# LSTM and FP4 feed-forward stage: quantizing steps, GpSimd products and input matmuls in another order

## The edit

Inside each step of the second stage:

- VectorE does x's steps 5 and 6 directly behind h of half 0, then the low part of h of half 0, h's step 6, and x's low part. All of these now stand ahead of silu. The waits of `quant_h` are split by the operation that needs them.
- ScalarE takes x's magnitude ahead of the high part of half 0, and x's copy ahead of the gate's sigmoid.
- GpSimd takes x's product first. The high product of h waits for x's low part, and the low product of h waits for the LSTM output of half 1.
- TensorE does the bias and half of the next tile's input products (one of two chunks) ahead of the transpose of h of half 1, and the other chunk behind it.
- SyncE issues x's transposes ahead of those of h.

```diff
@@ SyncE @@
-                for a, ready in enumerate(("hq_hi", "hq_lo")):
-                    ...
             if t2:
                 hold(sp, s["xq_lo"], t2.count(), "b_passed")
                 ...
+            if t4:
+                for a, ready in enumerate(("hq_hi", "hq_lo")):
+                    ...
@@ GpSimd @@
+            if t2:
+                pool.wait_ge(s["quant_x"], t2.count(Fp4.STEPS, Fp4.STEPS))
+                after(pool, s["xq_lo"], t2.count(back=1))
+                pool.tensor_tensor(blocks(xq, D), blocks(fp4_x.value, D), spread(fp4_x.scale, D),
+                                   ALU.mult).then_inc(s["xq_ready"], 1)
             if t4:
                 pool.wait_ge(s["quant_h"], t4.count(2, Fp4.STEPS))
+                after(pool, s["hq_hi"], t4.count(back=1))
+                after(pool, s["hq_lo"], t4.count(back=1))
                 pool.tensor_tensor(h_coarse[:, :], fp4_h.scale[:, :], one_h[:, :], ALU.mult).then_inc(s["h_parts"], 1)
                 ...
                 pool.wait_ge(s["quant_h"], t4.count(Fp4.STEPS, Fp4.STEPS))
+                if t2:
+                    pool.wait_ge(s["xq_lo"], t2.count())
                 ...   # high product of h
-            if t2:
-                ...   # product of x
                 ...
+                if t1:
+                    pool.wait_ge(s["h_ready"], t1.count(2, 2))
                 ...   # low product of h
@@ TensorE @@
-        def lstm_products(t, e):
+        def lstm_products(t, e, chunks=range(C)):
...
             if t5:
                 down(t5)
+            if t1 and t1.b < NT - 1:
+                lstm_bias(Tile(None, t1.b + 1), 0)
+                lstm_products(Tile(None, t1.b + 1), 0, [0])
             if t1:
                 h_transpose(t1, 1)
             if t1 and t1.b < NT - 1:
-                lstm_input(Tile(None, t1.b + 1), 0)
+                lstm_products(Tile(None, t1.b + 1), 0, [1])
@@ ScalarE @@
                 lstm_tanh(t1, 0)
-                lstm_hi(t1, 0)
             if t2:
                 ...   # x's magnitude
+            if t1:
+                lstm_hi(t1, 0)
+            if t2:
+                ...   # x's copy, the high part
             if t3:
                 ...   # the gate's sigmoid
-            if t2:
-                ...   # x's copy, the high part
@@ VectorE @@
                 lstm_h(t1, 0)
+            if t2:
+                quant_x(t2, [5, 6])
+            if t1:
+                lstm_lo(t1, 0)
             if t4:
                 quant_h(t4, [6])
-            if t1:
-                lstm_lo(t1, 0)
-            if t2:
-                quant_x(t2, [5, 6])
+            if t2:
+                dve.wait_ge(s["xq_hi"], t2.count())
+                dve.tensor_tensor(xq_split[:, 1, :], xq[:, :], xq_split[:, 0, :], ALU.subtract).then_inc(s["xq_lo"], 1)
             if t3:
                 ...   # silu, then silu times up
             if t1:
                 lstm_cell(t1, 1)
-            if t2:
-                ...   # x's low part
-            if t1:
                 lstm_h(t1, 1)
             if t3:
                 dve.wait_ge(s["hid_ready"], t3.count())
-                after(dve, s["hq_lo"], t3.count(back=1))
                 quant_h(t3, [1])
             ...
             if t3:
-                quant_h(t3, range(2, 5))
+                after(dve, s["h_parts"], t3.count(2, 2, back=1))
+                quant_h(t3, [2, 3])
+                after(dve, s["hq_lo"], t3.count(back=1))
+                quant_h(t3, [4])
```

More of the change, by code:

```diff
@@ L593, in step @@
                     sp.dma_start(x1_res[64 * e:64 * e + 64, q, :], x1_steps[t4.number() * 2 + e]).then_inc(x1_loaded[q], 16)
-                for a, ready in enumerate(("hq_hi", "hq_lo")):
-                    hold(sp, s[ready], t4.count(), "b_passed")
-                    hold(sp, s["down_ps"], t4.count(back=2), "b_passed")
-                    sp.dma_start_transpose(hqT16[:, q, a], hq_split[:, a]).then_inc(hqT_in[a], 16)
             if t2:
@@ L603, in step @@
                                            xq_split[64 * c:64 * c + 64, :, :].rearrange("p a n -> p (a n)")).then_inc(xqT_in, 16)
+            if t4:
+                for a, ready in enumerate(("hq_hi", "hq_lo")):
+                    hold(sp, s[ready], t4.count(), "b_passed")
+                    hold(sp, s["down_ps"], t4.count(back=2), "b_passed")
+                    sp.dma_start_transpose(hqT16[:, q, a], hq_split[:, a]).then_inc(hqT_in[a], 16)
             if t5:
@@ L718, in step @@
         def step(tiles):
[L719 to L729, removed]
+            t1, t2, _, t4 = tiles
             if t2:
@@ L736, in step @@
             if t4:
+                pool.wait_ge(s["quant_h"], t4.count(2, Fp4.STEPS))
+                after(pool, s["hq_hi"], t4.count(back=1))
+                after(pool, s["hq_lo"], t4.count(back=1))
+                pool.tensor_tensor(h_coarse[:, :], fp4_h.scale[:, :], one_h[:, :], ALU.mult).then_inc(s["h_parts"], 1)
+                pool.wait_ge(s["h_parts"], t4.count(1, 2))
+                pool.tensor_tensor(h_fine[:, :], fp4_h.scale[:, :], h_coarse[:, :], ALU.subtract).then_inc(s["h_parts"], 1)
+                pool.wait_ge(s["quant_h"], t4.count(Fp4.STEPS, Fp4.STEPS))
+                if t2:
+                    pool.wait_ge(s["xq_lo"], t2.count())
+                after(pool, hqT_in[0], t4.count(per=16, nth=16, back=1))
+                pool.tensor_tensor(blocks(hq_split[:, 0], FF), blocks(fp4_h.value, FF), spread(h_coarse, FF),
+                                   ALU.mult).then_inc(s["hq_hi"], 1)
                 pool.wait_ge(s["h_parts"], t4.count(2, 2))
                 after(pool, hqT_in[1], t4.count(per=16, nth=16, back=1))
+                if t1:
+                    pool.wait_ge(s["h_ready"], t1.count(2, 2))
                 pool.tensor_tensor(blocks(hq_split[:, 1], FF), blocks(fp4_h.value, FF), spread(h_fine, FF),
@@ L911, in lstm_bias @@
                           skip_group_check=True)
-        def lstm_products(t, e):
+        def lstm_products(t, e, chunks=range(C)):
             at = t.number() * 2 + e
-            for c in range(C):
+            for c in chunks:
                 for m, a in parts3:
@@ L1197, in step @@
                 fp4_x.magnitude(act, D).then_inc(s["magnet_x"], 1)
+            if t1:
+                lstm_hi(t1, 0)
+            if t2:
+                act.wait_ge(s["xq_ready"], t2.count())
+                after(act, xqT_in, t2.count(per=32, nth=32, back=1))
+                act.copy(xq_split[:, 0, :], xq[:, :]).then_inc(s["xq_hi"], 1)
             if t3:
@@ L1201, in step @@
                 act.activation(gate_sig[:, :], wide[:, 0:FF], ACT.Sigmoid, scale=1.0 / W_G).then_inc(s["gate_sig_ready"], 1)
-            if t2:
-                act.wait_ge(s["xq_ready"], t2.count())
-                after(act, xqT_in, t2.count(per=32, nth=32, back=1))
-                act.copy(xq_split[:, 0, :], xq[:, :]).then_inc(s["xq_hi"], 1)
             if t1:
@@ L1531, in step @@
                 lstm_cell(t1, 1)
-            if t2:
-                dve.wait_ge(s["xq_hi"], t2.count())
-                dve.tensor_tensor(xq_split[:, 1, :], xq[:, :], xq_split[:, 0, :], ALU.subtract).then_inc(s["xq_lo"], 1)
-            if t1:
                 lstm_h(t1, 1)
```

## What the kernel has to compute

```python
def step(carry, xw_t):                     # LSTM, xw_t = x @ Wx + b
    prev_h, prev_c = carry
    a = xw_t + prev_h @ Wh
    i, f, o = sigmoid(a[:, :H]), sigmoid(a[:, H:2*H]), sigmoid(a[:, 2*H:3*H])
    g = tanh(a[:, 3*H:])
    next_c = f * prev_c + i * g
    return (o * tanh(next_c), next_c), o * tanh(next_c)

def fp4_quant_dequant(x):                  # blocks of 16 along the last dim
    scale = maximum(max(abs(xb)) / 6.0, 1e-12)
    idx = searchsorted(_MID, abs(xb / scale))
    return _GRID[idx] * sign(xb / scale) * scale

gate, up = fp4_linear(x, w_gate), fp4_linear(x, w_up)        # 256 -> 704
out = x1 + fp4_linear(silu(gate) * up, w_down)               # 704 -> 256
```

## Where the time went without the edit

| what | value |
|---|---|
| median of 3 runs | 967.97 us (966.38 to 970.36) |
| profiled execution, its own time | 968.21 us |
| span of the profile | 966.5 us |
| TensorE busy, whole span | 777.3 us (80%) |
| VectorE busy, whole span | 764.1 us (79%) |
| GpSimd busy, whole span | 430.2 us (45%) |
| transposes of h, half 1, of two steps in a row | start at 736.58 and 749.34 us |
| f*c product of half 0 (line 1466), at 741.19 us | 0.28 us |
| GpSimd's product of x (line 734), at 745.94 us | 0.62 us |
| input products of one half (line 919), at 749.84 us | 12 matmuls, 1.46 us |

### Its profile

The page is one execution under the profiler, slowest core; times in us unless marked ns, Lnnn a source line. Parts: engine busy times, 40 slices in busy tenths (PEclk is TensorE's granted clock), DMA queues, the critical chain, the costliest instruction groups (busy, mean ns, idle before and its releaser), DMA issues. The chain is left out here.

```text
span 966.5 us, 22997 instructions
## 1 busy us (share of the span) xinstructions
PE 777.3 (80%) x7494; PEld 476.9 (49%) x7494; DVE 764.1 (79%) x1805; ACT 410.2 (42%) x1081; POOL 430.2 (45%) x596
## 2 busy tenths in 40 slices
PE   3447667788877878888876789999999999999965
PEld 1124344455545545555543446555555555555533
DVE  6177878777788787777764589999999999999983
ACT  2054545455555565555543333333333333333320
POOL 0055766766676666666652023233323323233332
PEclk9558879789899899888899989999999999999997
DMA  5864545556666666566531013332322333332232
GB/s 118 190 161 93 108 91 111 108 126 129 127 131 132 126 130 134 127 131 124 117 78 33 6 39 67 61 66 60 64 63 58 67 58 66 64 65 62 63 66 65
DMA packets 262382, 89.04 MB, mean 92 GB/s; under 512 B 233265, under 2 KB 261297, under 8 KB 262324
## 3 DMA queue, kind: packets, MB, share of 16 engines
q1 hardware_dynamic: 262324, 88.25, 44.5%
HBM read 25.19 MB, written 8.47 MB: 35 GB/s over the span
## 5 line engine op out<-in xcount | busy, mean ns | idle before, releaser
L782 PE MATMUL bank<-gu,xqT 128*128 128x512 f16 (+1 forms) x576 | 127.4, 368 | 8.0 <-DMA xqT<-xq_split 8.0
L728 POOL TENSOR_TENSOR ffn_room<-prob,h_coarse 128x704 f16<-128x704 f32 x32 | 44.1, 1378 | 154.0 <-DVE prob L171 154.0
L919 PE MATMUL bank<-wx,x1T 128*64 128x512 f16 x768 | 97.9, 392 | 4.2 <-DMA x1T<-x_split 4.2
L930 PE MATMUL bank<-wh,h 128*64 128x512 f16 x768 | 94.4, 381 | 0.7 <-ACT h L1184 0.7
L782 PEld LDWEIGHTS bank<-gu,xqT 128*128 128x128 f16 x576 | 55.9, 102 | 67.8 <-issue 12.0
L650 POOL TENSOR_TENSOR prob<-prob,row_max 128x520 f32<-128x520 f32 x64 | 68.8, 1075 | 42.3 <-DVE row_max L1349 42.3
L919 PEld LDWEIGHTS bank<-wx,x1T 128*64 128x64 f16 x768 | 78.7, 202 | 14.9 <-DMA x1T<-x_split 4.7
L1008 PE MATMUL bank<-dn,hqT 128*128 128x256 f16 x576 | 69.9, 277 | 7.6 <-DMA hqT<-ffn_room 6.6
L657 POOL TENSOR_TENSOR p<-prob,p 128x512 f16<-128x512 f32 x64 | 71.7, 1120 | 6.4 <-ACT p L1087 4.9
L810 PE MATMUL bank<-attn,xT 128*64 128x256 f16 x768 | 70.9, 337 | 0.0
L1008 PEld LDWEIGHTS bank<-dn,hqT 128*128 128x128 f16 x576 | 54.7, 99 | 26.5 <-issue 18.3
(11 more groups left out here) (192 smaller groups left out, 1888.1 us busy)
## 6 DMA issues: line engine op xcount, KB each, us to landing
vimg_in<-image_values SPq DMA_DIRECT2D x32, 136.0 KB, 3.1
x_in<-in_x_columns SPq DMA_DIRECT2D x16, 256.0 KB, 2.9
x_res<-in_x SPq DMA_DIRECT2D x16, 256.0 KB, 2.8
x_rows<-x_rows_sb SPq DMA_DIRECT2D x32, 128.0 KB, 1.8
ffn_room<-x_rows SPq DMA_DIRECT2D x64, 64.0 KB, 2.2
out<-ffn_room SPq DMA_DIRECT2D x64, 64.0 KB, 2.0
add_mask<-in_mask_Bx1x1xS_ff SPq DMA_DIRECT2D x2, 512.0 KB, 7.4
qkT<-qk SPq DMA_TRANSPOSE x64, 4.2
```

Source lines behind the costliest of these rows:

```text
L728: pool.tensor_tensor(blocks(hq_split[:, 0], FF), blocks(fp4_h.value, FF), spread(h_coarse, FF), ALU.mult).then_inc(s["hq_hi"], 1)
L782: last = pe.matmul(dst, lhs(a, c), rhs(b, c), start=first and c == 0 and a == b, stop=c == C - 1 and (a, b) == parts3[-1], skip_group_chec ...
L919: last = pe.matmul(bank[e][B * h:B * h + B, :], x1T16[m][:, c, :, at], half_cols(wx16, a, c, h), start=False, stop=True, skip_group_check= ...
L930: last = pe.matmul(bank[e][B * h:B * h + B, :], h16[:, m, c, :], half_cols(wh16, a, c, h), start=False, stop=True, skip_group_check=True)
```

## Expected

TensorE and VectorE were both taken to set the pace, with TensorE's idle time capping the gain: 0.4 of 0.9 us a step, so 12.25 us, over some 34 full steps 13.5 us. Predicted 954.5 us, range 946 to 965 us.

## On the chip

Change in run time: +0.52%.

The kernel after takes 974.86 us (median of 20 runs, 971.31 to 979.54), the kernel before 969.21 us (median of 20 runs on the same chips). The ratio is 1.0052, with a 95% interval of 1.0036 to 1.0067: slower by half a per cent, where a gain of 1.4% was forecast.

The account below looks back on a forecast made before the run.

Parts of the forecast that it names:

- The step that failed: Second stage, TensorE: half the input products and the bias fill the wait before h's second transpose, 0.4 us gained a step.
- the wait of 0.49 us: TensorE's wait before h's second transpose, to take the bias and six of twelve input matmuls that took 1.46 us.
- 0.9 us idle a step: TensorE in the second stage: 11.75 us of work in a 12.7 us step, 0.4 us of the idle time gained.
- 34 full steps: Second stage: the number of full steps over which the gain a step was summed, to 13.5 us.
- VectorE's relief: VectorE, second stage: 1.45 us a step freed by moving GpSimd's products, about 0.5 us given back.
- two conflicts with GpSimd: VectorE beside GpSimd's products of h: 1.16 us lost in x's step 5 and 0.29 us in f*c.
- h's second half: LSTM output of half 1 in each second-stage step: to come some 0.5 us sooner, from VectorE's relief.
- The term of 0.5 us: VectorE time given back as GpSimd's x product (0.62 us) and two small h products meet h's step 6.
- The way to the other side that was named: GpSimd's products block h's step 6 and x's low part in turn, about 1.1 us; slower by over 0.5%: chance 0.07.

## Review

### Why the prediction was wrong

**The main cause.** A step of the second stage has two transposes of the LSTM's output h on TensorE, one for each half (time step) of a tile, and so two stretches, from the transpose of half 0 to that of half 1 and from there to the next half 0. Half of the next tile's input products, with the bias, 0.99 us on TensorE, were put ahead of the transpose of half 1. With this move alone, made in the kernel before, the time was 977.27 us (ratio 1.0069, 1.0044 to 1.0094). With the rest of the change and without this move it was 967.92 us (0.9975, 0.9954 to 0.9996). The full change has 974.86 us (1.0052). The move costs 0.40 us a step in the one case (12.74 to 13.13 us) and 0.42 us in the other (12.73 to 13.15 us).

**The step that failed.** The prediction took TensorE's idle time as the bound and said that half the input products would fill the wait of 0.49 us before the transpose, while what stays behind it still covers the copy of h: 0.4 us gained a step. Two things are wrong in it. First, 0.99 us of work was moved into a wait of 0.5 to 0.6 us, so the stretch that ends with this transpose grew from 6.58 and 6.69 us to 7.00 us, with TensorE busy for all of it. Second, the stretch that begins with it, from which the work was taken, did not get shorter. It was full on TensorE before (6.03 of 6.03 us), but VectorE was busy for 5.75 us of it too, in a chain that begins at the same transpose: copy of h on ScalarE, low part on VectorE, the output's residual, steps 2 to 4 of the rounding of the hidden row, its magnitude on ScalarE, its step 5 on VectorE, then f*c, the cell and h of half 0. This chain kept the stretch at 6.10 us, with TensorE now busy for 5.42 us of it. The products left behind the transpose did cover the copy of h for TensorE, as was said; they did not cover it for VectorE, whose list stands still at the low part until the transpose is made. TensorE's idle time went from one side of the transpose to the other, and the step grew by 0.4 us.

That the chain and not TensorE held the second stretch was shown by moving VectorE's low part and residual behind the hidden row's step 4. The stretch then took 5.41 us in every second step, with TensorE busy for all of it, and the time fell to 962.33 us although the products stayed ahead of the transpose.

**The size of the idle time.** The forecast of 0.4 us gained out of 0.9 us idle a step was also too large. The 0.9 us came from a window up to 950 us, in which the pipeline already drains: the last transpose of h stands at 927.25 us. In two filled steps of the kernel before, TensorE is busy for 24.38 of 25.48 us, so 0.55 us a step is idle, and splitting the products takes 0.2 us of TensorE's own time (24.81 us after). So about 0.35 us a step was there to gain, an estimate from these windows. The sum also took 34 full steps, where there are 32 tiles and some of their steps fall into the filling; 23 steps were counted in the filled pipeline. None of this gives the sign.

**VectorE's relief was right in size.** The forecast was 1.45 us a step freed from two conflicts with GpSimd, and about 0.5 us given back to a new one. Step 5 of x's rounding went from 1.58 to 0.43 us and f*c from 0.57 to 0.28 us. From 700 to 900 us VectorE was busy for 189.81 us before and 168.95 us after; at 12.74 and 13.15 us a step this is 12.09 and 11.11 us, 0.98 us less.

**But h's second half did not come 0.5 us sooner.** That was forecast from VectorE's relief. Counted from the transpose of half 0, h of half 1 started at 6.24 and 6.35 us before, in two steps in a row, and at 5.87 and 6.66 us after. The reason is the new conflict: in one step the hidden row's step 6 on VectorE starts 0.04 us after x's product on GpSimd and takes 1.33 us, in the next it starts 0.05 us ahead, and the product takes 1.31 instead of 0.62 us; x's low part then waits 1.03 us and silu with it. It is one reason why the change without the moved products was hardly faster than the kernel before (967.92 us, a step of 12.73 instead of 12.74 us). The term of 0.5 us was about right as busy time, but too small for the wait. Without the products ahead of the transpose, making step 6 wait for the product brought the step from 12.73 to 12.53 us and the time from 967.92 to 962.06 us. In the full change the same wait brought h of half 1 to 6.00 and 6.09 us and still gained nothing (975.32 us), since the transpose stood behind the products on TensorE.

**The way to the other side that was named** was this conflict on VectorE, with about 974 us. The number is near the measured 974.86 us by luck, as the mechanism is not the one that made it: with the conflict taken away the time stays (975.32 us), with the products put back it goes (967.92 us).

**The port.** The Trainium skill, page "SBUF — State Buffer", section "Who interferes with whom", says that VectorE and GpSimd share one pair of ports as an exclusive lock and that the order of issue decides who blocks. The trace agrees: of the same two instructions, the hidden row's step 6 and x's product, about 0.05 us in their starts decides whether step 6 takes 1.33 instead of 0.88 us or the product 1.31 instead of 0.62 us, and silu times up, which reads PSUM, took 0.89 us partly beside GpSimd's product of 1.37 us. The loser was lengthened by 0.45 or 0.69 us, somewhat less than the other's own 0.62 or 0.88 us.

### What to carry to other kernels

Before work is moved into an engine's wait, compare its length with the wait, and look at what the instruction behind it releases: here 0.99 us in front of a transpose held up another engine's list, which runs in order and could not pass the instruction that waits. Work taken out of a stretch shortens it only if no other chain through the stretch is as long; the busy time of every engine in that one stretch (TensorE 6.03 and VectorE 5.75 of 6.03 us) is the warning. And read idle time from a window that holds filled steps alone (0.55 us a step here, and 0.9 us in a window that ran into the drain). When GpSimd's work is moved away from one VectorE operation, name the operation that it meets next and count the loser's own followers, not only the overlap.

### What was not expected of the hardware

The hardware loop's body holds two steps with the same lists of work, and they settled into a fixed alternation. In the change with the products put back behind the transpose, x's product took 0.62 us in one step and 1.31 us in the next, over the whole filled pipeline, and the stretch from half 0 to half 1 took 6.21 and 6.99 us. A difference of 0.1 us in the starts (GpSimd first by 0.04 us, VectorE first by 0.06 us) goes with one of 0.78 us; with step 6 always waiting for the product, 0.09 us was left of it (6.34 and 6.43 us). What makes the starts differ between the two steps is not shown. A small operation can be hit as well: GpSimd's product of 44 columns took 0.93 us beside the hidden row's step 6, against 0.28 us before the change.
